# Five-stage transformer on one core: four zero fills for each routing, another order of block loads and result copies, the output projection first in the joint attention stage, the second attention's tables loaded ahead, and gathers spread

**Profiler page.** One profiled execution on the slowest core, in us unless ns is written; L12 is line 12 of the kernel. 1 busy time (PEld: TensorE's weight loads), 2 busy tenths in 40 slices (PEclk: granted clock), 3 DMA queues, 4 the chain that ended last, 5 costly groups with the idle time before them and its releaser, 6 DMA issues.

```text
span 2815.7 us, 39401 instructions
## 1 busy us (share of the span) xinstructions
PE 2355.0 (84%) x11490; PEld 1605.0 (57%) x11490; DVE 2034.1 (72%) x4723; ACT 1377.6 (49%) x2035; POOL 937.3 (33%) x834
## 2 busy tenths in 40 slices
PE   4378477748579999959999999999999998899999
PEld 3366355536467777735555555555555554677777
DVE  6477477647568888857777777777777775688887
ACT  1177322247534444424656555656555665344444
POOL 6500466400156766641111111111111110455564
PEclk9999666679889999968999999999999999899999
DMA  6333111033268878820000000000000000688887
GB/s 158 113 106 109 41 34 32 25 131 125 71 143 175 167 162 179 159 72 13 18 16 16 15 15 15 15 15 15 15 15 15 15 16 8 142 179 186 185 178 159
DMA packets 123510, 230.32 MB, mean 82 GB/s; under 512 B 19524, under 2 KB 22599, under 8 KB 123015
## 3 DMA queue, kind: packets, MB, share of 16 engines
q1 hardware_dynamic: 115078, 212.04, 32.6%
q0 software_dynamic: 8320, 17.06, 2.3%
HBM read 183.94 MB, written 30.42 MB: 76 GB/s over the span
## 4 chain that ended last, share of the span: by engine, by line
PE 51%; issue 16%; DVE 13%; POOL 6%; ACT 6%; DMA 5%; SPq 2%; POOLq 1%; DVEq 0%; ACTq 0%
PE ps L1867 11%; PE ps L1891 9%; PE ps L1878 6%; PE ps L1594 5%; PE ps L1596 5%; PE ps L1595 4%; DMA gate_rows<-gates_dram 3%; POOL lo L603 2%; DVE m L1304 2%; POOL y_back_b L616 2%; ACT g L782 2%; PE ps L1940 1%; DVE shift L1476 1%; ACT xnT_hl L755 1%; PE ps L1608 1%
## 5 line engine op out<-in xcount | busy, mean ns | idle before, releaser
L1476 DVE TENSOR_REDUCE shift<-ps 128x1 fp32r<-128x512 f32 x1024 | 672.3, 686 | 142.5 <-PE ps L1867 135.5
L910 ACT ACTIVATE prob<-ps 128x1024 f32<-128x1024 f32 x512 | 524.9, 1026 | 378.6 <-PE ps L1878 374.8
L755 ACT ACTIVATE hi<-m 128x512 fp32r<-128x512 f32 x512 | 319.0, 632 | 415.2 <-DVE m L1304 414.5
L603 POOL TENSOR_TENSOR lo<-m,hi 128x512 fp32r<-128x512 f32 x256 | 345.5, 1354 | 326.1 <-ACT hi L755 306.0
L1867 PE MATMUL ps<-k_pad,q_st 128*128 128x512 f32 x1024 | 406.7, 439 | 29.8 <-DVE shift L1476 28.9
L1304 DVE SCALAR_TENSOR_TENSOR m<-ps,gate_rows 128x512 f32<-128x512 f32 x512 | 336.7, 682 | 113.9 <-DMA gate_rows<-gates_dram 56.7
L1867 PEld LDWEIGHTS ps<-k_pad,q_st 128*128 128x128 f32 x1024 | 180.0, 190 | 293.6 <-DVE shift L1476 263.8
L1878 PE MATMUL ps<-q_sh,k_pad 128*128 128x512 f32 x1024 | 331.8, 406 | 0.0
L1891 PE MATMUL ps<-prob,v_cols 128*32 128x512 f32 x2048 | 272.8, 605 | 0.4 <-ACT prob L910 0.4
L1594 PE MATMUL ps<-hi,vals_hl 128*128 128x512 f32 x512 | 210.9, 412 | 17.3 <-POOL lo L603 17.2
L1002 DVE TENSOR_TENSOR lo<-m,hi 128x512 fp32r<-128x512 f32 x256 | 210.0, 820 | 15.3
(11 more groups left out here) (219 smaller groups left out, 4154.3 us busy)
## 6 DMA issues: line engine op xcount, KB each, us to landing
gate_rows<-gates_dram SPq DMA_DIRECT2D x256, 512.0 KB, 10.4
w_blk<-w_dram SPq DMA_DIRECT2D x38, 514.5 KB, 3.7
k_pad<-k_st SPq DMA_DIRECT2D x256, 64.0 KB, 2.0
x_blk<-sorted_x SPq DMA_DIRECT2D x38, 256.0 KB, 3.4
sorted_y<-yb_rows SPq DMA_DIRECT2D x38, 256.0 KB, 2.0
out<-x SPq DMA_DIRECT2D x16, 256.0 KB, 17.0
sorted_x<-zeros SPq DMA_DIRECT2D x14, 256.0 KB
x<-in_x SPq DMA_DIRECT2D x1, 2560.0 KB, 13.0
```

The costliest lines, as they stand in the source:

```text
L603: pool.tensor_tensor(m["lo"][:, s], m["m32"][:, s], m["hi"][:, s].bitcast(F32), ALU.subtract).then_inc(sig(ph, "lo_pool"), 1)
L755: return act.activation(o, i, ACT.Copy)
L910: act.activation(prob[:, h % HP, 2 * half:2 * half + 2, :], ps[:, b0:b0 + 2, :], ACT.Exp, scale=SCALE).then_inc(sig(ph, "prob"), 1)
L1476: dve.tensor_reduce(shift[:, g % 2, b, c:c + 1], wide(PASS1 + b % 2), AXX, ALU.max, negate=True).then_inc(sig(ph, "qmax"), 1)
```

**Old kernel.**

| what | value |
|---|---|
| time, median of 3 (range) | 2811.19 us (2809.95 to 2811.82) |
| the profiled execution: time, span | 2817.53 us, 2815.7 us |
| busy: PE, DVE, ACT, POOL | 84%, 72%, 49%, 33% of the span |

**Reference program.**

```python
# x: (16, 512, 128) float32, so 16 tiles of 512 tokens with 128 channels
x = x + 0.5 * ffn0(layernorm(x))     # 4 experts, hidden 512, gelu, one expert chosen for each token
x = x + attn0(layernorm(x))          # see below, 16 heads of 8
x = x + 0.5 * ffn0(layernorm(x))
x = x + 0.5 * ffn1(layernorm(x))     # 32 experts of 64, relu, the top 4 sigmoid gates
x = x + attn1(layernorm(x))          # softmax attention with rotary tables, 16 heads of 8
x = x + 0.5 * ffn1(layernorm(x))

def attn0(x):                        # no keys or values: one projection w is used for all
    w = (x @ qkv_w.T) in heads       # (b, h, n, d)
    wn = w / norm over n
    pi = softmax over heads of sum_d(wn * wn) * temp
    dots = sum_n(pi / sum_n(pi) * w * w)
    return (-w * pi / (1 + dots)) @ out_w.T + out_b

def ffn1(x):
    gates = sigmoid(x @ expert_sel.T), kept where among the top 4, else 0
    return sum_e (relu(x @ keys[e]) * gates[:, e]) @ values[e]
```

**Change tried.**

- The last expert's region got four zero fills in a row, one for each block that could lie unused behind it. Now each expert gets one, and the row from which a block is loaded is limited to the last expert's last block; DVE works out that limit in three more small steps.
- The rows of block 0 are loaded right behind its weights, and those of each later block behind its own; before, the weights of five blocks went first.
- In the four-expert network ACT copies the next block's rows after the second hidden part instead of the third, and the results of the block before (bias and copy) after the third instead of the fourth.
- In the joint stage PE makes the output projection of the tile before at the start of a tile's turn instead of behind the head sums. DVE adds it to x before it subtracts the softmax's maximum instead of after.
- The tables and weights of the second attention are loaded once the last tile of the first 32-expert network has begun, instead of behind the barrier, and DVE splits them before that network's last addition. The big zero fill of the keys' buffer moves from POOL to DVE, behind the normalisation, and POOL's other fills wait for the normalisation.
- In the first 32-expert network the four gathers of a tile are issued at parts 0, 2, 4 and 6, instead of 6, 7, 8 and 9; their indices are copied at part 13 of the tile before.

The diff, without the buffer moves that only repeat, and without the removal of the function that it moves:

```diff
@@ -45,7 +45,7 @@
 NB0 = TILES + E0 - 1
-ROWS0 = REGION * E0 + (NB0 - 1) * SEQ
+ROWS0 = REGION * E0
 WCOL = 2 * FF0
@@ -279,6 +281,9 @@
+        oT = late_sb("oT", [P, SEQ])
+        o_all = late_sb("o_all", [P, BLK, D])
+        o_rcp = late_sb("o_rcp", [P, 2 * BLK, HPG])[:, 0:BLK]
         w_qk = late_sb("w_qk", [P, 4, 2, P], F32R)
@@ -286,22 +291,20 @@
         sin_t = late_sb("sin_t", [P, SEQ])
+        ident_r = late_sb("ident_r", [P, P], F32R)
+        with ExitStack() as once_own:
+            stage_l = [once_own.enter_context(nc.sbuf_tensor(f"stage_l{b}", [P, n], F32))
+                       for b, n in enumerate((2048, 512))]
         rope = late_sb("rope", [P, 3, SEQ])
         qk_hl = [late_sb(f"qk_hl{b}", [P, 2, 2, SEQ], F32R) for b in range(2)]
-        ident_r = late_sb("ident_r", [P, P], F32R)
         k_pad = late_sb("k_pad", [P, HEADS, SEQ], F32R)
...
         shift = late_sb("shift", [P, 2, BLK, P], F32R)
-        with ExitStack() as once_own:
-            stage_l = [once_own.enter_context(nc.sbuf_tensor(f"stage_l{b}", [P, 2048], F32)) for b in range(2)]
         prob = late_sb("prob", [P, HP, HPG, SEQ])
...
         o_raw = late_sb("o_raw", [P, 2, SEQ])
-        o_rcp = late_sb("o_rcp", [P, BLK, HPG])
-        o_all = late_sb("o_all", [P, BLK, D])
-        oT = late_sb("oT", [P, SEQ])
         late.close()
@@ -453,9 +456,8 @@
                                        max_val=e * REGION + TOKENS)
-                    for k in range(1 if e < E0 - 1 else E0):
-                        free = sorted_x[bass.ds(at + k * SEQ, SEQ), :].rearrange("(p s) d -> p s d", s=BLK)
-                        sp.dma_start(free, zeros[:]).then_inc(filled, 16)
+                    free = sorted_x[bass.ds(at, SEQ), :].rearrange("(p s) d -> p s d", s=BLK)
+                    sp.dma_start(free, zeros[:]).then_inc(filled, 16)
                 if ph == 0:
@@ -488,10 +490,10 @@
                     load_w(i)
-                for b in range(MOVES):
-                    sp.wait_ge(moved[b], 512 * (turn + 1))
-                sp.wait_ge(filled, 16 * (2 * E0 - 1) * (turn + 1))
-                for i in range(WB):
+                    if i == 0:
+                        for b in range(MOVES):
+                            sp.wait_ge(moved[b], 512 * (turn + 1))
+                        sp.wait_ge(filled, 16 * E0 * (turn + 1))
                     load_x(i)
@@ -525,7 +527,7 @@
-            sp.wait_ge(phase_end, 4 * 4)
+            sp.wait_ge(sig(3, "m"), (TILES - 1) * FB1)
             for n, (dst, src) in enumerate([
@@ -596,14 +598,14 @@
-                def step(t, fb, two_on, p=0):
+                def step(t, fb, two_on, p=0, gather=False):
                     if fb in POOL_FB:
...
                                            ALU.subtract).then_inc(sig(ph, "lo_pool"), 1)
-                    if ph == 3 and two_on and fb in (6, 7, 8, 9):
-                        collect_on(t, 1 - p, fb - 6)
+                    if ph == 3 and gather and fb in (0, 2, 4, 6):
+                        collect_on(t, 1 - p, fb // 2)
                     if fb == 10 and two_on:
@@ -625,13 +627,13 @@
                     for fb in range(CUT):
-                        step(t, fb, True)
+                        step(t, fb, True, p, True)
...
                     for fb in range(CUT, FB1):
-                        step(t, fb, two_more(t), p)
+                        step(t, fb, two_more(t), p, two_more(t))
                     for fb in range(CUT if more else 0):
-                        step(t + 1, fb, False)
+                        step(t + 1, fb, False, 1 - p, two_more(t))
                 return head, body
@@ -721,9 +723,10 @@
-                    def ahead4(t, p):
-
-                        bias(t)
+                    def ahead4(t, p, first=False):
+
+                        if not first:
+                            bias(t)
                         x_low(t, p)
@@ -731,14 +734,15 @@
                         rstd_of(4)(t, p)
+                        pool.wait_ge(sig(4, "xn"), t + 1)
                         pool.memset(shift[:].bitcast(F32), 0.0).then_inc(sig(4, "zeroed"), 1)
-                        pool.memset(k_pad[:].bitcast(F32), 0.0).then_inc(sig(4, "zeroed"), 1)
                         for b in range(2):
...
                         pool.wait_ge(sig(4, "tables"), 16 * 5)
-                        ahead4(t, p)
+                        ahead4(t, p, True)
+                        bias(t)
@@ -794,9 +798,9 @@
                         hidden(i, fb)
-                        if fb == 2 and i + 1 < NB0:
+                        if fb == 1 and i + 1 < NB0:
                             x_high(i + 1)
-                        if fb == 3 and i > 0:
+                        if fb == 2 and i > 0:
                             y_out(i - 1)
@@ -1167,10 +1171,12 @@
                     pc.settle()
+                    pc.step(dve.tensor_scalar(last_row[:], blocks_of[:, E0 - 1:E0], 1.0, float(SEQ), ALU.max, ALU.mult))
                     pc.step(dve.tensor_tensor(part_sum[:], blocks_of[:, 0:E0 - 1].unsqueeze(1)
...
                     pc.step(dve.tensor_reduce(ends[:], part_sum[:], AXX, ALU.add))
+                    pc.step(dve.tensor_scalar(last_row[:], last_row[:], float((E0 - 1) * REGION - SEQ), None, ALU.add))
                     pc.settle()
@@ -1185,8 +1191,10 @@
                     pc.settle()
-                    dve.scalar_tensor_tensor(out=table[:, NB0:2 * NB0], in0=begin_f[:], scalar=float(SEQ),
-                                             in1=expert_f[:], op0=ALU.mult, op1=ALU.add)\
+                    pc.step(dve.scalar_tensor_tensor(out=row_f[:], in0=begin_f[:], scalar=float(SEQ), in1=expert_f[:],
+                                                     op0=ALU.mult, op1=ALU.add))
+                    pc.settle()
+                    dve.tensor_scalar(table[:, NB0:2 * NB0], row_f[:], last_row[:, 0:1], None, ALU.min)\
                        .then_inc(sig(ph, "planned"), 1)
@@ -1255,6 +1263,18 @@
                 y_rows(NB0 - 1)
+
+            def attention1_weights():
+                dve.wait_ge(sig(4, "tables"), 16 * 5)
+                unstage(3, (flat(stack_sel[:]),))
+                qk_stage = stage_l[1][:].rearrange("p (a b) -> p a b", a=4)
+                dve.wait_ge(w_in, 16 * 5)
+                once.step(copy(w_qk[:, :, 0], qk_stage))
+                once.settle()
+                once.step(sub(w_qk[:, :, 1], qk_stage, w_qk[:, :, 0].bitcast(F32)))
+                once.step(copy(ident_r[:], ident[:]))
+                once.settle()
+                dve.sem_inc(sig(4, "weights"), 1)
@@ -1308,8 +1328,8 @@
                         low(before, FB1 - 1)
-                    if ph == 3 and two_on and fb == 5:
-                        dve.tensor_copy(y_idx[:, 1 - p], y_row[:, bass.ds((t + 3) * BLK, BLK)])\
+                    if ph == 3 and two_on and fb == 13:
+                        dve.tensor_copy(y_idx[:, p], y_row[:, bass.ds((t + 4) * BLK, BLK)])\
                            .then_inc(sig(ph, "y_idx"), 1)
@@ -1330,6 +1350,8 @@
                         normalise(ph, t + n, 0)
+                    if ph == 3:
+                        dve.tensor_copy(y_idx[:, 1], y_row[:, 3 * BLK:4 * BLK]).then_inc(sig(ph, "y_idx"), 1)
                     x_low(ph, t, p)
@@ -1344,6 +1366,8 @@
                         low(t, FB1 - 1)
+                        if ph == 3:
+                            attention1_weights()
                         add_y(t)
@@ -1424,12 +1448,11 @@
                         apply_norm(2, t - 2)
-                    if here(1):
-                        shifted(t + 1)
                     if here(-1):
...
                     if here(1):
+                        shifted(t + 1)
                         softmax(t + 1, (t + 1) % 2)
@@ -1486,21 +1497,23 @@
-                    attention1_weights()
+                    for n in range(GROUPS):
+                        last = dve.memset(k_pad[:, HPG * n:HPG * n + HPG].bitcast(F32), 0.0)
+                    last.then_inc(sig(ph, "zeroed"), 1)
                     for i in range(4):
                         rotary(t, i)
-                    dve.wait_ge(sig(ph, "zeroed"), 1)
+                    dve.wait_ge(sig(ph, "zeroed"), 3)
                     for h in range(AHEAD):
                         if h == HPG:
                             shifted_queries(t, 0)
@@ -1793,6 +1806,13 @@
                         return 0 <= t + n < TILES
+                    if here(-1):
+                        pe.wait_ge(sig(ph, "outT"), t)
+                        pe.matmul(rows4(YA), rank_c[0:3, 2], out_b0_3[:].unsqueeze(1).broadcast_to([3, BLK, D]),
+                                  start=True, stop=True)
+                        for b in range(BLK):
+                            last = more(rows4(YA)[:, b], outT[:, b * P:b * P + P], qkv_f[:, 1])
+                        last.then_inc(sig(ph, "y"), 1)
                     if here(-3):
@@ -1807,13 +1827,6 @@
                         last.then_inc(sig(ph, "s"), 1)
```

(17 more changed lines are left out.)

**After the run.** Run time went down by 2.9%.

| kernel | time, median (range) |
|---|---|
| before | 2811.03 us (2809.95 to 2811.82) |
| changed | 2727.81 us (2725.75 to 2733.82) |

The ratio is 0.9708, 95% interval 0.9691 to 0.9725: 83 us less. The profiled execution of the changed kernel took 2733.82 us and its span is 2732.0 us, 83.7 us under the span before.

What follows compares the result with a forecast made beforehand. PE and ACT take turns in the four-expert stages, with PE waiting in each block for ACT's result copy. The terms, 40 + 13 + 18 + 11 - 10 = 72 us, gave 2739 us, range 2712 to 2772 us.

Steps and rivals of the forecast that it cites:

- The term of 40 us: Four-expert stages: result copy one part earlier ends PE's wait, 1.1 us for each of 38 blocks, 40 us gained.
- The heads of the four-expert stages: Block 0's rows, behind fewer fills and weight loads, land about 6.5 us sooner: 13 us gained for two heads.
- The gathers: First 32-expert network: spreading POOL's row of gathers between low halves gives back 1.3 us a tile, 18 us.
- The joint stage: DVE's 1.95 us projection wait goes, but head sums and PE's work behind come 1 to 2 us later: 10 us lost.
- DVE's uncovered gap behind the softmax's maximum: Joint stage: DVE's addition no longer fills the gap behind the maximum; part of the 10 us loss.
- The head of the second attention: Without POOL's big fill and the wait for the tables' splitting, PE begins some 11 us sooner: 11 us gained.
- DVE's own fill of the keys' buffer: Second attention's head: the fill falls partly into DVE's wait for PE; the head is still counted at 11 us.
- The way to a slower kernel: ACT's copies wait for PE, blocks stay 8.3 us, gathers delay low halves, joint stage loses 2.5 us a tile: 2825 us; chance 0.02.

**Why the prediction was right, in direction and in size.**

The forecast was 2739 us with a range of 2712 to 2772 us, a gain of 72 us. The changed kernel took 2727.81 us instead of 2811.03 us, 83 us less.

**The main cause is the place of ACT's result copy in the four-expert stages.** The forecast read from the waits that PE stood 30.2 us in 19 blocks for this copy, the last of ACT's turn, and gave 1.1 us for a block and 40 us for both stages. With the copy moved up one part, and nothing else changed in the kernel before, 42.4 us fell away, half of the whole gain, and a block took 6.89 us instead of 8.01 on average. With the row copy moved up as well, as in the changed kernel, it took 6.81 us, 43.3 us over the 36 distances, and the first result copy of each stage came 1.5 to 1.9 us sooner behind the stage's first rows, for 3.4 us more. The row copy alone gave 9.4 us, so the two overlap. The term of 40 us was some 7 us too small. The forecast took a block to last some 8.3 us and PE's own work in it about 7 us. Both were right: in the middle of the stage a block took 8.32 us and takes 6.98 us, with PE busy for 98% of the time. But it counted only 1.1 us of that difference of 1.3, and made 40 us of 38 times 1.1 us, which are 41.8.

**The heads of the four-expert stages.** The forecast gave 13 us to the loads and fills, and the traces show 13.7 us. Loading rows and weights in pairs, with all seven fills kept, took 13.3 us off, and left the block distance at 8.01 us. The three fills that fell away give only 1.7 us, in the second head; in the first, the rows wait for the last scatter (the write of the normalised rows to their sorted places).

**The gathers.** The forecast compared the first 32-expert network's tile with that of the second, which has no gathers, and took 18 us. Putting the four gathers back in a row cost 18.8 us in that stage: a tile in its middle takes 26.82 us with them in a row and 25.35 us with them spread, which is nearly the 24.94 us of the network without gathers. PE's waits for POOL's low halves shrank from 34.5 to 4.3 us at the weight loads, and from 18.1 us to nothing at the products.

**The joint stage was forecast to lose 10 us, and lost 8.9.** That is between the two traces; over five traces with PE's old order and three with the new one the difference is 6.8 to 10 us. DVE's wait of 1.95 us for the projection did go away. PE, however, now waits for DVE's outT ahead of the head sums, and everything behind them in its stream is later: DVE then waits 2.25 us for the logits. A tile takes 14.26 us instead of 13.67 on average. With only DVE's order put back in the changed kernel it stayed at 14.28 us and the kernel took 2732.83 us; with PE's put back too it fell to 13.81 us and 2723.37 us. The forecast also laid a part of the loss on DVE's uncovered gap behind the softmax's maximum. That part missed: DVE's order makes no difference that the traces show, so the size of this term came out partly by luck.

**The head of the second attention was oversized: forecast 11 us, measured 7.1.** PE's product for the values there came 12 us sooner, counted from the first statistics, for both reasons that were named: the normalisation took 1.11 us instead of 11.17, and the tables were ready. But the forecast took DVE's own fill of the keys' buffer to fall partly into DVE's wait for PE, and put nothing for the rest. It did not look at who else waits for it. ACT may copy the first values only after all fills (start, length, engine; timeline of the changed kernel):

```profile
1155.24 1.76 DVE L1512 MEMSET k_pad<- 128x2048 f32 x1 [0.38 <-issue]
...
1161.66 1.76 DVE L1512 MEMSET k_pad<- 128x2048 f32 x1 [0.38 <-issue]
...
1163.46 0.60 ACT L759 ACTIVATE v_cols<-ps 128x512 f32<-128x512 f32 x1 [6.18 <-DVE k_pad L1512]
...
1164.11 0.80 PE L1607 MATMUL ps<-xnT_hl,w_qk 128*128 128x512 f32 x1 [4.64 <-ACT v_cols L759]
```

The value product ended at 1159.48 us, and PE stood 4.64 us for this copy, against 0.74 us before. Another 1.1 us went at the end of the stage ahead: from the end of POOL's last subtraction but one to the first statistics it took 9.7 us instead of 8.6. Placing the fill elsewhere was not tried, and no run put this head back by itself, so its account rests on the two traces.

**What is left.** The items add up to 77.6 us of the 83.7 us between the two spans (43.3 + 3.4 + 13.7 + 19.0 + 7.1 - 8.9, with the first head at 5.6 us). The first head of the profiled execution before was 5.0 us slower than in two other kernels with the same loads, and that of the changed kernel began 2.2 us later, which makes 2.8 us. The remaining 3.3 us lie in the second attention and the last stage behind this head, where the change leaves the order of the instructions as it was; their cause is open. A part of them can be spread: from the last normalisation of the first 32-expert network to the end, the traces of kernels with the same instructions there differ by up to 1.5 us.

**The way to a slower kernel** (2825 us) needed the block to stay at 8.3 us because ACT's copies would wait for PE. In the first 19 blocks the result copy waited for PE once, 1.8 us, and the row copy only for the first block's rows. It also needed the gathers to delay the low halves, whose waits shrank instead, and the joint stage to lose 2.5 us a tile, where it lost 0.59.

**What to carry to other kernels.**

An engine with spare time can still set the pace by the place of one short operation in its stream: look for a wait that returns once in every block, and move the operation that ends it up to where its input is ready. Read the length of such a turn in the middle of its stage: an average over the stage mixes in a start and an end that are shorter. Before an operation is put first in a stream, ask what its own input waits for: if that is the last result of another engine's turn, all work behind it inherits the wait, and the wait that was removed comes back under another name. And for a fill or any one-time step, list all that wait for its semaphore, not only the engine that it was taken from.

**What the runs showed of the hardware that was not expected.**

A large fill on POOL, with smaller ones behind it, stretched DVE's normalisation tenfold. The timeline of the kernel before (start, length, engine):

```profile
1225.58 11.17 DVE L1043 TENSOR_SCALAR xn<-x,meanvar,rstd 128x128 f32<-128x128 f32 x4 [1.57 <-POOL rstd L581]
...
1226.40 6.92 POOL L735 MEMSET k_pad<- 128x8192 f32 x1
```

The same four operations took 1.11 us with POOL idle. They ended at 1236.75 us, not behind this fill at 1233.32 us but behind the four smaller ones that followed it on POOL, the last of which ended at 1236.10 us. The other way round, POOL's last subtraction of a low half took 2.12 us instead of 1.3 while DVE converted the 2048-column table:

```profile
1142.35 1.22 DVE L1003 CAST stack_sel<-stage_l 128x2048 fp32r<-128x2048 f32 x1
...
1142.58 2.12 POOL L605 TENSOR_TENSOR lo<-m,hi 128x512 fp32r<-128x512 f32 x1 [1.48 <-ACT hi L759]
```

The Trainium skill, page "SBUF — State Buffer", section "SBUF: two separate sides", says that DVE and GpSimd (POOL here) share one pair of SBUF ports as an exclusive lock, held for a whole instruction, and that a DVE instruction takes part in this where, for one, it runs in a mode with two ports. The second case agrees: POOL's subtraction started when the cast had 1.0 us left, and took 0.8 us longer than alone. The first agrees in kind, with DVE held up over several POOL instructions and not over one; the traces do not show in which mode DVE ran.

In the joint stage the granted clock was 0.66 to 0.68 over the 15 tiles in the five kernels with PE's old order, and 0.58 to 0.60 in the three with the new one (the changed kernel, with the gathers put back, and with only DVE's order put back). In the new order PE stands 3.6 us a tile for DVE's outT. The logits' eight products took longer in a turn of the changed kernel than in one of the kernel before (start, length, engine):

```profile
423.83 1.71 PE L1641 MATMUL ps<-gate_w,xnT 128*128 128x4 f32 x8
```

```profile
466.89 1.05 PE L1628 MATMUL ps<-gate_w,xnT 128*128 128x4 f32 x8 [0.36 <-ACT xnT L755]
```

So a part of the 0.59 us a tile is probably time at the lower of the two clock levels (1.2 and 2.4 GHz); the runs do not separate it from the later start.
